# Cross attention: pairs of chunks, and new orders on GpSimd, ScalarE and VectorE

## The diff under test

Weights are split in pairs of chunks: one rounding and one subtraction for 256 keys, with a ring of 3 pairs in place of 6 chunks. Two chunks of values go into one PSUM bank and are evicted together. GpSimd makes the low part of the next queries after the third part of the sums, and no longer ahead of the first; it makes the low parts of the first two groups of the context ahead of the first and second part of the sums of period 2, and of the other two groups behind that period's sums. ScalarE's and VectorE's orders are laid anew to match: ScalarE rounds context group 0 before the first exponentials of period 2, group 1 after the second, groups 2 and 3 among the scores of period 3.

```diff
-NK, NV = 2 * NG, NCH
+NK, NV = 2 * NG, (NCH + 1) // 2
 KV_BATCH = 2 * (NK + NV)
 KV_FROM = (0, NK, NK + NV, 2 * NK + NV, KV_BATCH)
 NBANK = 5
-RING = 6
+RING = 3
+NPAIRS = (NCH + 1) // 2
+PAIRS = [range(2 * p, min(2 * p + 2, NCH)) for p in range(NPAIRS)]
...
-def kv_bank(n):
-    return (n + NBANK - 1) % NBANK
+def kv_bank(j, n):
+    return (n + (NBANK - 1) * (j % 2)) % NBANK
...
                 for j in range(NJ):
-                    if j == NJ - 1 and not last:
+                    for part in range(NPART):
+                        if j == 2 and not last and part < 2:
+                            low_ctx(unit, part)
+                        sums(unit, j, part)
+                        if part == 2 and not (last and j == NJ - 1):
+                            low_queries(unit, j + 1)
+                    if j == 2 and not last:
                         low_ctx(unit, 2)
                         low_ctx(unit, 3)
-                    if not (last and j == NJ - 1):
-                        low_queries(unit, j + 1)
-                    for part in range(NPART):
-                        sums(unit, j, part)
-                        if j == 2 and not last and part < 2:
-                            low_ctx(unit, part)
...
+                    c, w, wide_ = PAIRS[n][0], CW[PAIRS[n][0]], WC * len(PAIRS[n])
+                    out = vhi[0:w, c:c + len(PAIRS[n])].rearrange("p c d -> p (c d)")
+                    nc.scalar.activation(out, bank[0:w, kv_bank(j, n), 0:wide_], ACT.Copy).then_inc(kv_hi, 1)
...
-            def high_weights(unit, j, c):
+            def high_weights(unit, j, p):
+                c, n = PAIRS[p][0], len(PAIRS[p])
                 w = CW[c]
                 need(act, exp_ok, unit, NJ * NPART, j * NPART + c // PART + 1)
-                free = j * NCH + c - RING if c >= RING else (j - 1) * NCH + latest(NCH, RING, c)
+                free = j * NCH + PAIRS[p - RING][-1] if p >= RING else (j - 1) * NCH + PAIRS[latest(NPAIRS, RING, p)][-1]
                 need(act, pv_ok, unit, CHUNKS, free + 1)
-                nc.scalar.activation(pth[0:w, c % RING], pr[0:w, c], ACT.Copy).then_inc(hi_ok, 1)
+                nc.scalar.activation(pth[0:w, pair_slots(p)], pr[0:w, c:c + n], ACT.Copy).then_inc(hi_ok, 1)
...
-            def period(unit, j, before, after, first, last):
+            def period(unit, j, before, after, last):
+                ctx_next = not last
                 for c in range(NCH):
-                    if before and c + RING < NCH:
-                        high_weights(unit, j - 1, c + RING)
+                    p = c // 2 + RING
+                    if before and c % 2 == 0 and p < NPAIRS:
+                        high_weights(unit, j - 1, p)
                     scores_out(unit, j, c)
-                at = (4, 6, 8, 8) if j % 2 == 0 else (2, 3, 4, 4)
-                if j == NJ - 1 and not last:
-                    high_ctx(unit, 2)
-                for n in range(NK if j % 2 else NV):
-                    if after:
-                        high_kv(unit, j, n)
-                    if n == 0 and before:
-                        out_raw(unit, j)
-                    if n == 1 and j == NJ - 1 and not last:
-                        high_ctx(unit, 3)
-                    for part in range(NPART):
-                        if n == at[part]:
-                            exponentials(unit, j, part)
-                            if part < 2:
-                                high_weights(unit, j, 2 * part)
-                                high_weights(unit, j, 2 * part + 1)
-                            if part == NPART - 1:
-                                for c in range(4, RING):
-                                    high_weights(unit, j, c)
-                    if n == at[-1] + 1 and after:
-                        high_queries(unit, j + 1)
-                    if j == 2 and not last and n in (9, 11):
-                        high_ctx(unit, (n - 9) // 2)
+                    if j == NJ - 1 and ctx_next and c in (8, NCH - 1):
+                        high_ctx(unit, 2 if c == 8 else 3)
+                if j % 2 == 0:
+                    for n in range(NV):
+                        if after:
+                            high_kv(unit, j, n)
+                        if n == 0 and before:
+                            out_raw(unit, j)
+                        if n == 1:
+                            if j == 2 and ctx_next:
+                                high_ctx(unit, 0)
+                            exponentials(unit, j, 0)
+                            high_weights(unit, j, 0)
+                        if n == 2:
+                            exponentials(unit, j, 1)
+                            high_weights(unit, j, 1)
+                            if j == 2 and ctx_next:
+                                high_ctx(unit, 1)
+                        if n == 3:
+                            exponentials(unit, j, 2)
+                            exponentials(unit, j, 3)
+                            if after:
+                                high_queries(unit, j + 1)
+                        if n == 4:
+                            high_weights(unit, j, 2)
+                else:
+                    for n in range(NK):
+                        if after:
+                            high_kv(unit, j, n)
+                        if n == 0 and before:
+                            out_raw(unit, j)
+                        if n == 2:
+                            exponentials(unit, j, 0)
+                            high_weights(unit, j, 0)
+                        if n == 3:
+                            exponentials(unit, j, 1)
+                            high_weights(unit, j, 1)
+                        if n == 4:
+                            exponentials(unit, j, 2)
+                            exponentials(unit, j, 3)
+                            if after:
+                                high_queries(unit, j + 1)
+                        if n == 5:
+                            high_weights(unit, j, 2)
...
-            def low_weights(unit, j, c):
-                w = CW[c]
-                need(dve, hi_ok, unit, CHUNKS, j * NCH + c + 1)
-                nc.vector.tensor_tensor(ptl[0:w, c % RING], pr[0:w, c], pth[0:w, c % RING].bitcast(F32),
-                                        ALU.subtract).then_inc(lo_ok, 1)
+            def low_weights(unit, j, p):
+                c, n = PAIRS[p][0], len(PAIRS[p])
+                w, s = CW[c], pair_slots(p)
+                need(dve, hi_ok, unit, NJ * NPAIRS, j * NPAIRS + p + 1)
+                nc.vector.tensor_tensor(ptl[0:w, s], pr[0:w, c:c + n], pth[0:w, s].bitcast(F32), ALU.subtract).then_inc(lo_ok, 1)
...
+                row_max(unit, j)
+                if j % 2 == 0:
+                    shift(unit, j, 0)
+                    if before:
+                        row_sum(unit, j)
+                    low_kv(unit, j, 0)
+                    shift(unit, j, 1)
+                    low_kv(unit, j, 1)
+                    shift(unit, j, 2)
+                    shift(unit, j, 3)
+                    low_kv(unit, j, 2)
+                    if before:
+                        divide(unit, j)
+                    low_weights(unit, j, 0)
+                    low_kv(unit, j, 3)
+                    low_kv(unit, j, 4)
+                    low_weights(unit, j, 1)
+                    low_kv(unit, j, 5)
+                    low_kv(unit, j, 6)
+                    low_weights(unit, j, 2)
+                else:
                     if after:
-                        for n in range(*upto):
-                            low_kv(unit, j, n)
-
-                kv((0, 1))
-                row_max(unit, j)
-                shift(unit, j, 0)
-                if before:
+                        low_kv(unit, j, 0)
+                    shift(unit, j, 0)
+                    if after:
+                        low_kv(unit, j, 1)
                     row_sum(unit, j)
-                kv((1, 3))
-                shift(unit, j, 1)
-                kv((3, 5) if j % 2 == 0 else (3, 4))
-                shift(unit, j, 2)
-                shift(unit, j, 3)
-                kv((5, 6) if j % 2 == 0 else (4, 5))
-                if before:
+                    shift(unit, j, 1)
+                    if after:
+                        low_kv(unit, j, 2)
+                    shift(unit, j, 2)
+                    shift(unit, j, 3)
+                    if after:
+                        low_kv(unit, j, 3)
                     divide(unit, j)
-                for n in range(RING):
-                    low_weights(unit, j, n)
-                    if j % 2 == 0:
-                        kv((6 + n, 7 + n))
-                    elif 5 + n < NK:
-                        kv((5 + n, 6 + n))
-                if j % 2 == 0:
-                    kv((6 + RING, NV))
+                    low_weights(unit, j, 0)
+                    if after:
+                        low_kv(unit, j, 4)
+                        low_kv(unit, j, 5)
```

(96 more changed lines are left out.)

## The computation

```python
# latents: (16, 56, 512), the normalized x; context: (16, 1500, 512)
hidden_states = jnp.concatenate([context, latents], axis=1)              # 1556 keys
q = (latents @ Wq).reshape(b, q_len, 4, 8, 128)                          # 32 heads in 4 groups
k = (hidden_states @ Wk).reshape(b, kv_len, 4, 128)
v = (hidden_states @ Wv).reshape(b, kv_len, 4, 128)
scores = jnp.einsum('bqhgd,bkhd->bhgqk', q, k) * 128 ** -0.5
attn = jax.nn.softmax(scores, axis=-1)
out = jnp.einsum('bhgqk,bkhd->bqhgd', attn, v).reshape(b, q_len, 32 * 128)
return out @ Wo
```

## The kernel as it stood

| what | before |
| --- | --- |
| profiled execution | 3321.86 us, span 3320.1 us |
| TensorE matmul busy | 3072.1 us, 93% |
| VectorE busy | 2292.6 us, 69% |
| ScalarE busy | 1778.5 us, 54% |
| GpSimd busy | 1537.1 us, 46% |
| longest waits of TensorE: matmuls of keys, values and scores for the key maximum (line 945) | 88.0 us in 47 waits, 5.4 us the longest |
| pace of the scores copied out on ScalarE (line 864), start to start | 1.22 us a chunk at TensorE's own pace, 1.49 where VectorE and GpSimd hold it |
| adds over the chunks on GpSimd (line 820) | 704, mean 1341 ns |
| low parts of the weights on VectorE (line 970) | 832, mean 985 ns |

### Profiler output for the unedited kernel

One profiled execution on the slowest core, in us unless ns is written; L12 is line 12 of the kernel. 1 busy time (PEld: TensorE's weight loads), 2 busy tenths in 40 slices (PEclk: granted clock), 3 DMA queues, 4 the chain that ended last, 5 costly groups with the idle time before them and its releaser, 6 DMA issues. The chain is left out here.

```text
span 3320.1 us, 56193 instructions
## 1 busy us (share of the span) xinstructions
PE 3072.1 (93%) x17542; PEld 2679.7 (81%) x17542; DVE 2292.6 (69%) x3256; ACT 1778.5 (54%) x3312; POOL 1537.1 (46%) x1225
## 2 busy tenths in 40 slices
PE   7997989999999999998999899999998999997978
PEld 6766988888788888887888888888888888885867
DVE  4551158787777878787878787878787878784234
ACT  2332246666566666666656656566666656653321
POOL 0002225556555464646565646464646565543230
PEclk9998999999999999999999999999999999997989
DMA  1115410101011111111110101010101010103521
GB/s 58 30 31 189 146 63 9 53 19 45 26 38 31 32 31 32 32 37 29 34 50 14 51 12 51 12 51 12 51 15 51 12 54 11 32 9 107 188 86 44
DMA packets 206069, 156.44 MB, mean 47 GB/s; under 512 B 149872, under 2 KB 181088, under 8 KB 204592
## 3 DMA queue, kind: packets, MB, share of 16 engines
q1 hardware_dynamic: 196096, 132.78, 13.9%
q10 hardware_dynamic: 8832, 16.52, 1.3%
q0 software_dynamic: 816, 3.19, 0.2%
HBM read 113.92 MB, written 34.87 MB: 45 GB/s over the span
## 5 line engine op out<-in xcount | busy, mean ns | idle before, releaser
L820 POOL TENSOR_TENSOR ca_keysum<-ca_keysum,ca_weights 128x448 f32<-128x448 f32 (+1 forms) x704 | 943.9, 1341 | 58.4
L970 DVE TENSOR_TENSOR ca_weights_lo<-ca_weights,ca_weights_hi 128x448 fp32r<-128x448 f32 (+1 forms) x832 | 808.5, 985 | 23.6 <-ACT ca_weights_hi L877 22.7
L864 ACT ACTIVATE ca_weights<-ca_bank 128x448 f32<-128x448 f32 (+1 forms) x832 | 451.7, 544 | 548.7 <-POOL ca_keysum L820 265.0
L802 POOL TENSOR_TENSOR ca_q_lo<-ca_q_raw,ca_q_hi 128x448 fp32r<-128x448 f32 x64 | 97.0, 1516 | 1088.9 <-ACT ca_q_hi L841 1088.9
L945 DVE TENSOR_TENSOR ca_keymax<-ca_bank,ca_keymax 128x448 f32<-128x448 f32 (+1 forms) x704 | 435.2, 618 | 202.8 <-ACT ca_weights L864 192.0
L86 PE MATMUL ca_bank<-split_w_hi,split_ctx_hi 128*128 128x256 f32 (+1 forms) x1664 | 478.5, 288 | 7.8 <-DVE ca_keymax L945 7.8
L877 ACT ACTIVATE ca_weights_hi<-ca_weights 128x448 fp32r<-128x448 f32 (+1 forms) x832 | 455.2, 570 | 45.3 <-PE ca_out L88 35.1
L956 DVE TENSOR_TENSOR ca_weights<-ca_weights,ca_max_wide 128x1792 f32<-128x1792 f32 (+1 forms) x256 | 419.8, 1661 | 85.0 <-PE ca_max_wide L1090 85.0
L88 PE MATMUL ca_bank<-split_w_hi,split_ctx_lo 128*128 128x256 f32 (+1 forms) x1664 | 466.4, 280 | 0.0
L87 PE MATMUL ca_bank<-split_w_lo,split_ctx_hi 128*128 128x256 f32 (+1 forms) x1664 | 465.5, 280 | 0.0
L86 PE MATMUL ca_bank<-split_ctx_hi,split_w_hi 128*128 128x384 f32 (+1 forms) x1024 | 371.8, 363 | 89.9 <-DVE ca_keymax L945 80.2
(11 more groups left out here) (169 smaller groups left out, 5604.7 us busy)
## 6 DMA issues: line engine op xcount, KB each, us to landing
split_ctx_raw<-ctx SPq DMA_DIRECT2D x45, 768.0 KB, 5.6
qT<-qp_q_stage ACTq DMA_DIRECT2D x32, 448.0 KB, 2.5
ca_q_raw<-qT SPq DMA_DIRECT2D x64, 224.0 KB, 2.9
oT<-ca_out_stage SPq DMA_DIRECT2D x64, 224.0 KB, 2.8
oe_o_raw<-oT SPq DMA_DIRECT2D x32, 448.0 KB, 3.5
split_ctx_raw<-ctx SPq DMA_DIRECT2D x15, 696.0 KB, 4.7
qp_w_raw<-w_q SPq DMA_DIRECT2D x32, 256.0 KB, 2.7
oe_wo_raw<-w_o SPq DMA_DIRECT2D x32, 256.0 KB, 2.7
```

Source lines behind the costliest of these rows:

```text
L802: nc.gpsimd.tensor_tensor(qlo[:, b], qraw[:], qhi[:, b].bitcast(F32), ALU.subtract).then_inc(q_lo, 1)
L820: nc.gpsimd.tensor_tensor(su[0:w], su[0:w], pr[0:w, c], ALU.add).then_inc(sum_ok, 1)
L864: nc.scalar.activation(pr[0:w, c], bank[0:w, c % NBANK, 0:NQ], ACT.Copy).then_inc(s_out, 1)
L970: nc.vector.tensor_tensor(ptl[0:w, c % RING], pr[0:w, c], pth[0:w, c % RING].bitcast(F32), ALU.subtract).then_inc(lo_ok, 1)
```

## Timing with the edit

New time over old: 1.1229, so slower.

The kernel takes 3733.1 us after the change (median of 4 runs, 3730.86 to 3734.16), against 3323.15 us before on the same chip (4 runs): 410 us more, a ratio of 1.1229, with a 95% interval of 1.1209 to 1.1248. It is slower, as forecast, but by nearly twice the forecast 217 us, and outside the range of 3430 to 3640 us.

The account below looks back on a forecast made before the run. TensorE was taken as bound by the chain behind the weight sums in cross attention: 23 us waits less 12 given back, plus 3 for the clock, 14 us for 15.5 sequences, 217 us, giving 3540 us (range 3430 to 3640).

Parts of the forecast that it names:

- The chain: In cross attention, the next queries' low half stands behind eleven GpSimd sums: about 16 us, against TensorE's 11 us of other work.
- The length of the chain: Eleven GpSimd sums of 1.19 to 1.34 us take 13 to 15, queries 1.4 more; TensorE waits some 23 us a sequence.
- The clock: TensorE's clock in cross attention falls after waits of 5 us too, adding some 3 us a sequence.
- What is given back: In cross attention's score stages, the old 5.4 us wait and about 2.3 us in three others return: 12 us a sequence.
- The context: For the third head, two context roundings of 3.9 us come ahead of GpSimd's sums: about 10 us of TensorE wait.
- The pairs: Paired evictions and splits save ScalarE and VectorE fixed costs, off the path; no size given.
- The other side: In cross attention, GpSimd keeps 1.19 us a sum, TensorE's clock stays up; time ends near 3290 us; chance of faster 0.07.

## Review

### Why the prediction had the direction right and the size wrong

**The main cause.** Cross attention goes through four periods a sequence, one for each key/value head. The change makes the low half of the next queries, without which TensorE can start no score of the next head, after eleven of GpSimd's sums. TensorE then waits 521.9 us in 63 waits for it, where it waited for it not at all. That move alone, put into the kernel before, takes 3781 us against 3320; the changed kernel with that operation put back ahead of the sums takes 3275 us in place of 3733. The two differences, 461 and 458 us, agree, so this is shown: it was the one move's doing. The rest of the change gives 46 us back.

**The chain.** The prediction said that the queries stand behind eleven sums, and that this chain is longer than what TensorE still has to do. That held in every period. GpSimd was less than half busy before and is so after; what matters is which of its results TensorE needs next, not its share.

**The length of the chain: mis-sized.** This is the step that failed. The chain was put at about 16 us, with sums of 1.19 to 1.34 us and 1.4 us for the queries, and TensorE was given 11 us of other work. The waits came to some 23 us a sequence (5 us behind keys, 4 us behind values, and 10 us at the last head; these four add up to 24); measured, 6.7, 6.1, 8.3 and 12.1 us, 33.2 in all. The queries' operation is shorter than assumed, 1.13 us, but the eleven sums take 16.3 to 17.0 us in place of 13 to 15, so the chain from the first sum takes 17.4 to 18.1 us, and TensorE gets to its wait after 10.0 to 11.8 us. At the last head, from the first context rounding, it is 25.0 against 13.2 us. The mean of the page before, 1.34 us, hid that a sum has two lengths. Single operations of the kernel after, first GpSimd's, then VectorE's beside them:

```profile
1930.35 1.15 POOL L825 TENSOR_TENSOR ca_keysum<-ca_keysum,ca_weights 128x448 f32<-128x448 f32 x1
...
1931.58 1.89 POOL L825 TENSOR_TENSOR ca_keysum<-ca_keysum,ca_weights 128x448 f32<-128x448 f32 x1
...
1933.55 1.15 POOL L825 TENSOR_TENSOR ca_keysum<-ca_keysum,ca_weights 128x448 f32<-128x448 f32 x1
...
1936.73 1.88 POOL L825 TENSOR_TENSOR ca_keysum<-ca_keysum,ca_weights 128x448 f32<-128x448 f32 x1
...
1927.46 2.53 DVE L987 TENSOR_TENSOR ca_weights<-ca_weights,ca_max_wide 128x1792 f32<-128x1792 f32 x2
...
1930.92 1.53 DVE L1002 TENSOR_TENSOR ca_weights_lo<-ca_weights,ca_weights_hi 128x896 fp32r<-128x896 f32 x1
...
1936.55 1.07 DVE L1002 TENSOR_TENSOR ca_weights_lo<-ca_weights,ca_weights_hi 128x896 fp32r<-128x896 f32 x1
```

A sum takes 1.15 us, and starts 1.24 us after the one before it. One that starts while VectorE subtracts the high weights from the weights (line 1002, both operands in SBUF) takes 1.88 us: it ends some 1.0 us after the subtraction does. The other way round, the subtraction that starts at 1930.92, 0.58 us before a sum ends, takes 1.53 us in place of 1.07. Four such collisions fall into the eleven sums that start at 1926.62, 2.9 us. The Trainium skill, SBUF — State Buffer, section "SBUF: two separate sides", says that the pair of ports that VectorE and GpSimd share is an exclusive lock for the whole instruction, taken by a VectorE operation with two SBUF inputs, and that the later of the two is blocked; the trace agrees in these four, 1.88 us against 1.15. It does not in every case. Two periods on, a sum started 0.50 us ahead of a subtraction and yet took 2.58 us, while the subtraction kept its 1.07 us; why is open:

```profile
2020.15 2.58 POOL L825 TENSOR_TENSOR ca_keysum<-ca_keysum,ca_weights 128x448 f32<-128x448 f32 x1
...
2020.65 1.07 DVE L1002 TENSOR_TENSOR ca_weights_lo<-ca_weights,ca_weights_hi 128x896 fp32r<-128x896 f32 x1
```

Beside the subtraction of the row maximum (line 987, one operand in PSUM) the sums kept their length: the two that start at 1927.86 and 1929.10 take 1.16 and 1.17 us. In the kernel before, sums and subtractions collided too, but behind the queries; what they cost there was not measured.

**The clock: mis-sized.** The prediction gave it some 3 us a sequence on top of what the kernel before lost. It fell in every period. The twelve, ten, eight and ten matmuls after the four waits of a sequence have 0.37 us between starts in place of 0.20, which makes some 7 us a sequence. With matmuls that nothing reads filling the waits, the kernel took 3631 us in place of 3733, which is 103 us, or 6.6 us for each of 15.5 sequences. The kernel before had one such stretch a sequence, 5.8 us at 0.50 behind its wait of 5.3 us, with matmuls of 384 columns 0.32 us apart in place of 0.18: some 2.6 us, an estimate from these rows. The change added the difference, 4 to 5 us: 4.0 by these figures, and 4.9, or 76 us in all, by proportion of the mean granted clocks (0.910 after the change, 0.967 before it, 0.987 with the waits filled), both estimates. The Trainium skill, TensorE: Matmul & The Clock Gate, section "HAM oscillation — how this bites in real kernels", describes the same pattern, a kernel whose every wait makes the next burst of matmuls start at the low clock; the trace agrees, with a granted clock of 0.50 for the 4.6 us after a wait of 6.7 us.

**What is given back.** The prediction had 12 us a sequence. The loss is 410 us over 15.5 sequences, 26.5 us. With 33.2 us of waits and 4 to 5 us of added clock loss, 11 to 12 us must have come back, so this term was about right. It is a remainder and was not measured by itself; the profiles bear out a part of it. TensorE idles 248 us before and 646 us after, 398 us more, though the new waits alone are 522 us: 124 us of other waits are gone, 8 us a sequence. The sum falls short by some 12.5 us a sequence, which is the 193 us between forecast and result: 10 us of it in the waits, the rest in the clock and in what came back.

**The context.** The two roundings ahead of the last head's sums were named as an added delay. With them behind the queries the kernel takes 3656 us, 77 us less, and the wait there falls from 12.1 to 7.3 us.

**The pairs.** What they save on ScalarE and VectorE was said to lie off the path. With the queries' operation put back ahead of the sums, all the rest of the change is worth 46 us. TensorE idles about as long in that kernel as in the kernel before (253 us against 248) and is busy for 44 us less (3028 us against 3072), so its matmuls follow each other more closely. Whether the pairs or the new orders do that stays open.

**The other side** held that the sums keep 1.19 us, since VectorE mostly reads PSUM in that stage, and that TensorE's clock stays up. Both failed: VectorE's weight subtractions stand in the same stage, and the clock fell in every period.

### What to carry to other kernels

On an engine that works its queue in order, an operation that another engine waits for goes ahead of sums that nobody needs yet, even if the engine then idles for the operand: here GpSimd's 20 us of idle time a period did little harm, and putting sums into it ahead of that operation cost some 460 us. Before an order is changed, measure for each operation the time from its turn to its first waiter, and add up what stands in front with the lengths it has beside the other engine's work in the new place, not with its mean. A wait of TensorE is then priced with the matmuls at the lower clock that follow it: here some 76 of the 410 us, by the estimate from the granted clocks.

### What the runs showed of the hardware

A GpSimd add of two 128x448 float32 tiles in SBUF takes 1.15 us, and 1.88 us when it starts during a VectorE subtraction of two SBUF operands; a VectorE operation with one operand in PSUM (2.53 us for two) leaves it at 1.16 us. One add that started 0.50 us ahead of such a subtraction took 2.58 us. TensorE's granted clock was 0.50 one microsecond into a wait of 6.7 us and for 4.6 us after it; it was still 1.00 for the first 4.4 us of a wait of 8.3 us, and in the kernel before for the first 4.2 us of one of 5.3 us. In the kernel with the queries one part earlier, TensorE waited only 0.82 us and then, after six matmuls, 1.07 us, and the first score after that took 0.74 us, with a mean granted clock of 0.68 in the next 5 us (0.50 in the first three); after a single wait of 2.91 us, two periods later, it was 1.00. So a short wait was no guarantee for the clock, nor a longer one its fall.
